# A fused conditional layer and recurrence: the setup laid out anew, and VectorE's side work cut in halves and moved to other steps

### What is the reference?

```python
# x (32, 512, 512) fp32: batch, time, features; cond (32, 512); W0, Wx, Wh (512, 512); bias (512)
ys = cond / sqrt(512)
d = rsqrt(einsum('bi,io->bo', ys * ys, W0 * W0) + 1e-8)
x = x + einsum('bsi,io->bso', x * ys[:, None, :], W0) * d[:, None, :]    # layer 0
xw = x @ Wx + bias                                                     # layer 1
h = cond
for t in range(512):
    h = tanh(xw[:, t] + h @ Wh)
    out[:, t] = x[:, t] + h
```

### What does the change do?

In the setup GpSimd no longer writes scaled copies of the weights; VectorE makes each low part straight from the raw weight, its scale and the high part, in four pieces per chunk. The variance products come ahead of the high ones, with products of zeros between them, and the first products go in three passes (high, x's low part, the weight's low part). x1 of block 0 is summed on VectorE. The setup's chains of one-column operations are interleaved with other work. The products of block 1 begin at step 3 of block 0. In all blocks VectorE's transposes and the scaling of layer 0's result are cut in two halves, and the tables put them in other steps, ahead of h's low part (EARLY) or behind it (LATE); GpSimd's order and ScalarE's tables change too.

```diff
+        HALF = STEPS // 2
-        TURN_OUT_AT = {TURN_LAST_AT: 3, 7: 0, 10: 1, 13: 2}
-        SCALE_OUT_AT = {2: 0, 4: 1, 6: 2, 8: 3}
-        TURN_IN_AT = {0: 0, 1: 1, 3: 2, 9: 3}
-        X_ABS_AT = {0: 0, 3: 1, 5: 2, 6: 3}
-        X_SCALE_AT = {1: 0, 2: 1, 4: 2, 10: 3}
-        X1_HIGH_AT = {3: 0, 5: 1, 7: 2, 9: 3}
+        SUM_AT = {0: (3, 1), 3: (0, 0), 4: (0, 1), 7: (1, 0), 9: (1, 1), 11: (2, 0), 12: (2, 1), 15: (3, 0)}
+        TURN_OUT_EARLY_AT, TURN_OUT_LATE_AT = {1: (3, 0), 7: (0, 1), 10: (1, 0), 14: (2, 1)}, {1: (3, 1), 5: (0, 0), 10: (1, 1), 13: (2, 0)}
+        SCALE_OUT_EARLY_AT, SCALE_OUT_LATE_AT = {2: (0, 0), 4: (1, 0), 5: (1, 1), 6: (2, 0), 8: (3, 0)}, {2: (0, 1), 6: (2, 1), 8: (3, 1)}
+        LAST_TURN_AT = {0: (2, 1), 3: (3, 0), 9: (3, 1)}
+        TURN_IN_EARLY_AT, TURN_IN_LATE_AT = {11: (0, 0), 12: (0, 1), 13: (1, 0), 15: (2, 0)}, {14: (1, 1)}
+        X_ABS_AT = {0: 0, 1: 1, 3: 2, 7: 3}
+        X_SCALE_AT = {0: 0, 1: 1, 2: 2, 10: 3}
+        X1_HIGH_AT = {3: 0, 6: 1, 8: 2, 9: 3}
         XS_HIGH_AT = {8: 0, 11: 1, 13: 2, 14: 3}
         XW_OUT_AT = {12: 0, 13: 1, 14: 2, 15: 3}
+        FIRST_UNITS_AT = {3: (0, 1), 4: (2, 3), 5: (4, 5), 6: (6,), 7: (7,)}
...
GpSimd, blocks 1 and later:
                 if turn:
-                    scale_in(i + 2, 0, par)
+                    for grp in range(3):
+                        scale_in(i + 2, grp, par)
                 if prod:
                     x1_sum(i + 1, 0, 1 - par)
-                if turn:
-                    scale_in(i + 2, 1, par)
-                if prod:
                     x1_low(i + 1, 0, 1 - par)
                     x1_sum(i + 1, 1, 1 - par)
-                if turn:
-                    scale_in(i + 2, 2, par)
-                if prod:
+                    x1_sum(i + 1, 2, 1 - par)
                     x1_low(i + 1, 1, 1 - par)
-                    x1_sum(i + 1, 2, 1 - par)
-                    x1_low(i + 1, 2, 1 - par)
-                    x1_sum(i + 1, 3, 1 - par)
                 if turn:
                     xs_low(i + 2, 0)
                 if prod:
+                    x1_low(i + 1, 2, 1 - par)
+                    x1_sum(i + 1, 3, 1 - par)
                     x1_low(i + 1, 3, 1 - par)
                 if turn:
                     scale_in(i + 2, 3, par)
...
VectorE, halves:
+                ts = slice(grp * GROUP + half * GROUP // 2, grp * GROUP + (half + 1) * GROUP // 2)
+                v.transpose(x_t[:, n % 2, :, ts, :].rearrange("p c t b -> p t c b"),
+                            x_rows[:, n % 2, ts]).then_inc(x_turned, 1)
...
+                ts, at = slice(half * HALF, (half + 1) * HALF), slice(half * HALF * B, (half + 1) * HALF * B)
+                v.tensor_tensor(zd[:, m % 2, at].rearrange("p (t b) -> p t b", t=HALF),
+                                mm_ps[m][:, at].rearrange("p (t b) -> p t b", t=HALF), over_time(zd_factor[:, m, :], HALF),
                                 ALU.mult).then_inc(zd_ready, 1)
...
VectorE, setup:
+            def low_part(w, w_raw, w_hi, w_lo, k, hi_ready, ready):
+                dve.wait_ge(hi_ready, k + 1)
+                for m in range(FC):
+                    part, rows = slice(m * P, (m + 1) * P), w_raw[:, k, :].rearrange("p (q m f) -> p m q f", q=NQ, m=FC)
+                    v.scalar_tensor_tensor(out=w_lo[:, k, part].rearrange("p (q f) -> p q f", q=NQ), in0=rows[:, m],
+                                           scalar=ups[:, w:w + 1], in1=w_hi[:, k, part].rearrange("p (q f) -> p q f", q=NQ),
+                                           op0=ALU.mult, op1=ALU.subtract).then_inc(ready, 1)
...
+            def setup_layer1():
+                dve.wait_ge(bound_part, 6)
+                for m in range(FC):
+                    scale_out(0, m, 0)
+                    scale_out(0, m, 1)
+                    if m < 3:
+                        scale_step(WH, m)
+                    x1_sum(m)
...
+                for k in range(FC):
+                    wx_low(k)
+                    if k < 3:
+                        bound(1, k)
...
                 for k in range(FC):
                     wh_low(k)
+                    bound(1, 3 + k)
+                bound(1, 7)
+                first_scale(1)
+                for grp in range(NG):
+                    turn_whole(1, grp)
...
TensorE:
             def first_layer0():
                 for k in range(FC):
                     variance_part(k)
+                    if k == 2:
+                        setup_max_sum(W0)
+                pe.wait_ge(xs_hi_ready, NG)
+                for k in range(FC):
                     pe.wait_ge(w0_hi_ready, k + 1)
-                    high_products(k, w0_hi, xs_hi)
+                    for m in range(FC):
+                        mm(mm_ps[m][:], w0_hi[:, k, cols(m)], xs_hi[:, k, :], start=(k == 0), stop=False)
...
+                    if i_is(i, 0):
+                        for u in FIRST_UNITS_AT.get(s, ()):
+                            layer0_unit(1, u)
```

More of the change, by code:

```diff
@@ L127, in cond_resid_kernel @@
         ones, zeros = sb("ones", [P, P], BF16), sb("zeros", [P, 2 * P], FP16)
[L128 to L134, removed]
+        cond_up_t, ys_unit, zd_factor = (sb(n, [P, FC, B]) for n in ("cond_up_t", "ys_unit", "zd_factor"))
+        ys_first = [sb(f"ys_first{n}", [P, FC, B]) for n in range(2)]
+        COND, W0, WX, WH, XB = range(5)
+        quad_in, quad_out = ([sb(f"{n}_{w}", [P, SQ]) for w in ("cond", "w0", "wx", "wh", "x")]
+                             for n in ("quad_in", "quad_out"))
+        w_abs = {w: sb(f"w_abs{w}", [P, FC]) for w in (W0, WX, WH)}
         x_abs, x_max, x_exp = sb("x_abs", [P, NG]), sb("x_max", [P, 1]), sb("x_exp", [P, 2], I32)
@@ L351, in block_body @@
[L351 to L354, removed]
+                    scale_first(0)
+                    scale_first(1)
+                    xs_low(1, 0)
+                    scale_first(2)
+                    xs_low(1, 1)
+                    scale_first(3)
+                    xs_low(1, 2)
+                    xs_low(1, 3)
+                    return
+                if i_is(i, 0):
+                    x1_sum(1, 0, 1)
+                    x1_low(1, 0, 1)
+                    x1_sum(1, 1, 1)
+                    x1_sum(1, 2, 1)
+                    scale_in(2, 0, 0)
+                    x1_low(1, 1, 1)
+                    x1_low(1, 2, 1)
+                    x1_sum(1, 3, 1)
+                    scale_in(2, 1, 0)
+                    x1_low(1, 3, 1)
+                    xs_low(2, 0)
+                    scale_in(2, 2, 0)
+                    scale_in(2, 3, 0)
@@ L399, in link, with scale_step @@
                 dve.wait_ge(dve_done, done[0])
[L402 to L411, removed]
+            def scale_step(w, k):
+                if k:
+                    dve.wait_ge(scale_part[w], k)
+                c = slice(w, w + 1)
+                if k == 0:
+                    if w == COND:
+                        dve.wait_ge(cond_ready, 1)
+                        v.tensor_reduce(quad_in[w][:, 0:1], cond_t[:].rearrange("p c b -> p (c b)"), AX.X, ALU.max,
+                                        apply_absolute_value=True).then_inc(scale_part[w], 1)
+                    elif w == W0:
+                        dve.wait_ge(w_abs_done[w], FC // 2)
+                        dve.wait_ge(w0_half_max, 1)
+                        v.tensor_reduce(quad_in[w][:, 0:1], w_abs[w][:, 0:3], AX.X, ALU.max).then_inc(scale_part[w], 1)
+                    else:
+                        dve.wait_ge(w_abs_done[w], FC)
+                        v.tensor_reduce(quad_in[w][:, 0:1], w_abs[w][:], AX.X, ALU.max).then_inc(scale_part[w], 1)
+                if k == 1:
+                    v.transpose(quad_out[w][:], quad_in[w][:]).then_inc(scale_part[w], 1)
+                if k == 2:
+                    v.tensor_reduce(maxima[:, c], quad_out[w][:], AX.X, ALU.max).then_inc(scale_part[w], 1)
+                if k == 3:
+                    dve.wait_ge(max_summed[w], 1)
+                    v.tensor_single_scalar(exps[:, c], max_ps[w].bitcast(I32), 23,
+                                           op=ALU.logical_shift_right).then_inc(scale_part[w], 1)
+                if k == 4:
+                    v.tensor_scalar(exps[:, c], exps[:, c], 32.0, None, ALU.max).then_inc(scale_part[w], 1)
+                if k == 5:
+                    v.tensor_scalar(ups[:, c].bitcast(I32), exps[:, c], -268.0, -float(1 << 23), ALU.add,
+                                    ALU.mult).then_inc(scale_part[w], 1)
+                if k == 6:
+                    v.tensor_scalar(downs[:, c].bitcast(I32), exps[:, c], -14.0, float(1 << 23), ALU.add,
+                                    ALU.mult).then_inc(scale_part[w], 1)
@@ L437, in bound @@
                 if k == 7:
+                    dve.wait_ge(scale_part[WX], DOWN_PART)
                     v.tensor_scalar(xw_down[:, n:n + 1], x_down[:, n:n + 1], wx_down, None, ALU.mult).then_inc(bound_part, 1)
[L440 to L445, removed]
```

(234 more changed lines are left out.)

378 lines of the change are left out of this document (147 added, 231 removed).

### What did one profiled run look like?

One profiled execution on the slowest core, in us unless ns is written; L12 is line 12 of the kernel. 1 busy time (PEld: TensorE's weight loads), 2 busy tenths in 40 slices (PEclk: granted clock), 3 DMA queues, 4 the chain that ended last, 5 costly groups with the idle time before them and its releaser, 6 DMA issues.

```text
span 1201.6 us, 48079 instructions
## 1 busy us (share of the span) xinstructions
PE 1173.4 (98%) x19680; PEld 785.1 (65%) x19680; DVE 984.7 (82%) x4037; ACT 750.7 (62%) x2853; POOL 629.1 (52%) x520
## 2 busy tenths in 40 slices
PE   8689999999999999999999999999999999999997
PEld 6256666666666666666666666666666666666664
DVE  6678888888888888888888888888888888888777
ACT  5566666666666666666666666666666666665542
POOL 3755446555545655554565554565555456555420
PEclk8899999999999999999999999999999999999999
DMA  9013233213233312323321332332232333121012
GB/s 203 19 28 72 56 72 73 54 38 73 58 69 73 72 42 51 72 55 73 72 62 43 60 72 56 73 73 49 46 70 62 66 72 72 42 50 38 20 37 54
DMA packets 140187, 73.40 MB, mean 61 GB/s; under 512 B 7232, under 2 KB 138432, under 8 KB 139968
## 3 DMA queue, kind: packets, MB, share of 16 engines
q1 hardware_dynamic: 139040, 70.22, 26.7%
q10 hardware_dynamic: 928, 0.13, 0.1%
HBM read 36.77 MB, written 33.55 MB: 59 GB/s over the span
## 4 chain that ended last, share of the span: by engine, by line
PE 94%; DVE 2%; issue 1%; POOL 1%; ACT 1%; DVEq 0%; ACTq 0%; POOLq 0%
PE rec_ps L1030 22%; PE mm_ps L923 18%; PE mm_ps L925 18%; PE mm_ps L924 18%; PE rec_ps L1011 17%; DVE pre_hi L629 1%; PE mm_ps L879 1%; PE mm_ps L931 1%; POOL x L327 1%; PE h_ps L891 0%; POOL xw L327 0%; DVE pre L637 0%; ACT h_parts L757 0%; DVE x_lo L528 0%; POOL x L317 0%
## 5 line engine op out<-in xcount | busy, mean ns | idle before, releaser
L757 ACT ACTIVATE h_parts<-pre 128x64 f16<-128x64 f32 x1024 | 253.8, 248 | 416.5 <-DVE pre L637 416.5
L629 DVE SCALAR_TENSOR_TENSOR pre_hi<-rec_ps,downs,xw 128x64 f32<-128x64 f32 x1022 | 243.2, 279 | 150.4 <-PE rec_ps L1030 111.6
L1011 PEld LDWEIGHTS rec_ps<-h_parts,wh_lo 128*128 128x128 f16 x8192 | 279.3, 96 | 128.9 <-ACT h_parts L757 15.3
L1030 PE MATMUL rec_ps<-h_parts,wh_hi 128*128 128x64 f16 x8192 | 326.1, 193 | 1.1 <-issue 0.9
L1011 PE MATMUL rec_ps<-h_parts,wh_lo 128*128 128x32 f16 x8192 | 286.4, 176 | 2.3 <-DVE x_exp L427 1.3
L1030 PEld LDWEIGHTS rec_ps<-h_parts,wh_hi 128*128 128x128 f16 x8192 | 268.0, 98 | 3.8 <-issue 1.2
L303 POOL TENSOR_TENSOR xs<-x_t,ys_unit 128x512 f32<-128x512 f32 x124 | 158.4, 1277 | 208.4 <-ACT x_t L738 208.4
L637 DVE SCALAR_TENSOR_TENSOR pre<-rec_ps,downs,pre_hi 128x64 f32<-128x64 f32 x1022 | 238.4, 275 | 0.0
L309 POOL TENSOR_TENSOR xs_lo<-xs,xs_hi 128x512 f16<-128x512 f32 x126 | 146.9, 1166 | 169.5 <-ACT xs_hi L717 169.4
L646 DVE TENSOR_TENSOR h_parts<-h_ps,h_parts 128x64 f16<-128x64 f32 x1022 | 184.1, 209 | 39.8 <-ACT h_ps L758 30.9
L758 ACT ACTIVATE h_ps<-pre 128x64 f32<-128x64 f32 x1024 | 212.7, 208 | 0.0
(11 more groups left out here) (112 smaller groups left out, 1051.4 us busy)
## 6 DMA issues: line engine op xcount, KB each, us to landing
out_dram<-y_rows SPq DMA_DIRECT2D x252, 128.0 KB, 2.4
x_rows<-in_x_dram SPq DMA_DIRECT2D x124, 256.0 KB, 5.6
x_rows<-in_x_dram SPq DMA_DIRECT2D x8, 128.0 KB, 3.7
w_raw<-in_L_cond_weight_dram SPq DMA_DIRECT2D x8, 128.0 KB, 4.7
wh_raw<-in_L_cond_Wh_dram SPq DMA_DIRECT2D x4, 256.0 KB, 7.0
wx_raw<-in_L_cond_Wx_dram SPq DMA_DIRECT2D x4, 256.0 KB, 10.0
out_dram<-y_rows SPq DMA_DIRECT2D x4, 64.0 KB, 1.7
out_dram<-y_rows SPq DMA_DIRECT2D x6, 32.0 KB, 1.6
```

Of the source, the lines that this page charges most:

```text
L629: v.scalar_tensor_tensor(out=pre_hi[:, HALVES[half]], in0=rec_ps[half][:, :, 0, 0:B], scalar=first_down[:] if i_is(n, 0) else wh_down, in1 ...
L757: a.activation(h_parts[:, HALVES[half], 0, :], pre[:, HALVES[half]], ACT.Tanh).then_inc(h_hi_ready[half], 1)
L1011: mm(rec_ps[half][:, m % 2, 1, 0:B], wh_lo[:, k, cols(m)], h_parts[:, k, 0, :], start=(m % 2 == 0 and k == 0), stop=False, skip_group_chec ...
L1030: last = mm(rec_ps[half][:, m % 2, :, 0:B], wh_hi[:, k, cols(m)], h_parts[:, k, :, :], start=False, stop=(m % 2 == 1 and k == FC - 1), ski ...
```

### What were the times without the change?

| what | before |
| --- | --- |
| median of 3 runs | 1204.5 us (1204.26 to 1205.18) |
| the profiled execution, its span | 1203.41 us, 1201.6 us |
| TensorE matmul busy | 1173.4 us (98%) |
| VectorE busy | 984.7 us (82%) |
| ScalarE busy | 750.7 us (62%) |
| GpSimd busy | 629.1 us (52%) |
| shares of the chain that ended last | TensorE 94%, VectorE 2%, issue 1%, GpSimd 1%, ScalarE 1% |
| granted TensorE clock, 20 to 30 us | 0.50 |
| granted TensorE clock, 80 to 1180 us | 1.00 |
| TensorE busy from 40 to 45 us | 0.16 us of 5 |

### Did it help?

Change in run time: +2.6%.

The changed kernel takes 1235.98 us (median of 4 runs, 1234.88 to 1237.04) where the kernel before took 1204.38 us in the same session: ratio 1.0261, 95% interval 1.0244 to 1.0279. It is slower by 31.6 us. The profiled execution has a span of 1235.2 us; it is the slowest of the four, so the two traces lie 33.6 us apart, 2 us more than the medians.

The account below looks back on a forecast made before the run. TensorE was taken to set the pace, held by late VectorE or ScalarE work. From 1204.5 us, minus 7 for setup, plus 48 for 29 blocks at net 1.65 us, came 1245; it predicted 1243 us, range 1194 to 1259.

Parts of the forecast that it names:

- The larger wait: Step 9 of steady blocks: ScalarE waits for three GpSimd operations, ends at 623.4, tanh due 621.8; about 1.45 us lost.
- The smaller wait: Steady blocks, from step 2: GpSimd scales before summing x1's first chunk; ScalarE waits and the tanh loses about 0.7 us.
- The strongest other way: Steady blocks: GpSimd early enough, waits don't hold the tanh, both gains stand, 1182 us; faster by over 0.2%: chance 0.24.
- VectorE's halves: Steady blocks: halves free h's low part; about eleven of 16 steps gain 0.045 us, 0.5 us a block.
- The setup: Program start: GpSimd's weight scaling leaves the path, block 1's input work moves; 10 us earlier, 7 us net.
- the second term: Setup: a longer block 0 takes back 3 us of the 10 us gained.

Follow-up runs that it names:

- the kernel with both moves: Changed kernel with xs's low part behind x1's fourth sum and x1's first sum ahead of the third scaling in GpSimd's list: 1176.63 us.
- the five other kernels with the same setup: The follow-up kernels, each the changed kernel with one or two edits: 1195.55, 1218.2, 1176.63, 1195.25 and 1223.13 us.

### Why the forecast of a slower kernel was right, and which terms were off

The forecast was 1243 us with a range of 1194 to 1259; the changed kernel took 1236 us against 1204.4 us.

**The main cause.** GpSimd's new order in the steady blocks puts work with time to spare ahead of work that ScalarE wants soon, and ScalarE's list puts what waits for that work ahead of the recurrence's tanh. With two moves in GpSimd's list put back, and all else of the change kept, the kernel took 1176.6 us, 59.4 us less. So 59 us were lost by the order and 27 us won by the rest; the measured loss of 31.6 us is the difference.

**The larger wait, forecast at 1.45 us a block.** The step was: at step 9 ScalarE stands before x1's fourth high part until GpSimd has done xs's low part, x1's third low part and the fourth sum in a row. In the trace of the changed kernel these take 1.16, 1.11 and 1.24 us, ScalarE stands 2.52 us, and the two steps concerned take 5.77 us in place of 4.32, so 1.45 us. That the figure agrees to the hundredth is luck: the forecast's own times (ScalarE done at 623.4 us, the tanh due at 621.8) make the tanh 1.6 us late, and it wrote 1.45 without saying why. In the trace the tanh is 1.56 us late, and the step after it takes 2.05 us in place of 2.16, which gives 0.11 back; the forecast has no such term. With xs's low part moved behind the sum, and that alone, the kernel took 1195.6 us, 40.4 us less; 29 x 1.45 is 42 us.

**The smaller wait, forecast at 0.7 us a block.** The step was: the third scaling of the next input stands ahead of x1's first sum, and ScalarE stands before that chunk's high part and then makes an absolute sum before the tanh. In the trace the tanh of step 4 is 0.72 us late and the step after it again 0.11 us short, so the two steps took 0.61 us more than without it (4.93 in place of 4.32). With the sum moved ahead of the scaling, and that alone, the kernel took 1218.2 us, 17.8 us less; 29 x 0.61 is 17.7 us. So the places that the forecast read from the lists and the durations of the trace before were right in both waits.

**Why a late high part costs so much.** ScalarE is only 60% busy, but it runs its list in order: while it stood 2.52 us before the fourth high part, the tanh behind it stood too, though VectorE's additions for it began at 636.16 us and took 0.47, and the tanh came at 638.03. Two ways lead from GpSimd's lateness to the end: when ScalarE made that high part one step later, the tanh was on time, and TensorE stood 0.82 us for the low part in its own products (a step of 3.16 us in place of 2.19); the kernel took 1223.1 us, so only 12.9 us came back, where removing the delay itself brought 40.4. The place in ScalarE's list was thus not the cause by itself.

**GpSimd's durations.** A sum of 512 columns took GpSimd 1.27 us; in the changed setup VectorE makes the same sum with a scaling in it in 0.75 us, and a product of two inputs of 512 columns, xs from x_t, takes 1.27 us on GpSimd and 0.68 on VectorE. The Trainium skill, GPSIMD Engine Reference, section 3.1 (Elementwise — side-by-side cycle accounting), puts an addition of two inputs of 2048 columns on GpSimd at 1.96 times VectorE's time. The trace agrees nearly: 1.27 against 0.68 us is 1.9.

**The strongest other way, that GpSimd would be early enough.** The forecast gave a faster kernel a chance of 0.24, if the two waits did not hold the tanh. That did not happen: the places of GpSimd's operations were those taken from the trace of before. The 1182 us that the forecast named for that case, however, is near what the kernel with both moves took (1176.6 us).

**VectorE's halves, forecast at 0.5 us a block.** The step was: h's low part, which TensorE's second group of products waits for, stands behind 0.7 us of side work, and halves leave that gap empty. In the kernel before, the twelve steps of a block with an undivided transpose or scaling ahead of h's low part took 2.21 us (the first, at the seam, 2.24) and steps 12 and 14, without one, 2.16 us. The chain of before has the second group in a step without (first row) and in one with it (second row):

```profile
598.59 0.47 PE rec_ps L1030 x16
603.08 0.52 PE rec_ps L1030 x16
```

After, nearly all steps take 2.16 us and the group 0.47. The 14 steps inside a block gave 0.50 us, as forecast; the seam between two blocks (the last step and the first) gave 0.20 us more, 4.36 us in place of 4.56, which the forecast had left out. Over 29 blocks that is 20 us; the forecast had 15, over 30 blocks. With the halves of five steps put back ahead of h's low part, the kernel without the waits took 18.6 us more and just those steps grew to 2.27 us, or 2.35. What helps is thus the place of half the work behind h's low part. The cut alone costs: two halves held h's low part 0.66 us, one whole piece 0.60. No run puts the whole pieces back, so the 0.045 us a step is read from the step times of the two traces. The Trainium skill, Vector Engine (DVE) Microarchitecture Reference, section 5.2 (Measured stream behaviour on trn2), gives about 75 ns per instruction beside the rate, measured on streams of 32-bit integers. The trace agrees, with 0.06 us for the second instruction.

**The setup, forecast at 7 us net.** It gave 4.7 in the two traces: the first tanh came 11.0 us sooner (10 forecast), and block 0 took 6.3 us more (3 forecast). The forecast had no working for either, so the 10 is luck, and the second term was mis-sized. The 11.0 is itself uncertain: in the five other kernels with the same setup the first tanh came at 55.3 to 55.7 us and not at 57.3. Their granted clock was 1.00 from 10 to 20 us and the changed kernel's trace has 0.83 there, which fits the later start but isn't shown to be its cause. One thing that the forecast doesn't name has changed in the setup: from 20 to 30 us TensorE was busy all 10 us at a granted clock of 0.50 before and 8.55 us at 1.00 after, with products of zeros now between the first ones. How much of the 11 us comes from this was not tried. Steps 0 to 2 of block 0 have no large products any more and take 2.4 us each all the same, while the products left out of them still have to be done: steps 3 to 5 take 4.82, 3.46 and 3.45 us. At half the clock the second group of the recurrence's products took 1.01 us in steps 0 to 2 (62.89 us), where it takes 0.63 at full clock (608.63 us), so the 2.4 us hold for half the clock; no run shows these steps at full clock. In the trace the granted clock is 0.50, 1.2 GHz, from 57 to 64 us, after 7 us without one matmul (50 to 57 us); its mean is 0.67 from 64 to 67.5, where it rises while TensorE is busy throughout, and 1.00, 2.4 GHz, after that. The windows of the changed kernel (columns: stretch, its us, then busy us and count of TensorE, its weight loads, VectorE, ScalarE and GpSimd, then granted clock, DMA share and GB/s):

```profile
50.00:57.00 7.00, 0.00 (x0) 0.00 (x0) 3.26 (x11) 2.16 (x4) 7.00 (x7) 0.69 0.62 135
57.00:64.00 7.00, 4.72 (x97) 4.25 (x98) 5.07 (x23) 6.01 (x23) 1.93 (x2) 0.50 0.10 16
64.00:67.50 3.50, 3.50 (x12) 1.38 (x11) 1.76 (x9) 1.92 (x6) 0.00 (x0) 0.67 0.02 5
67.50:75.00 7.50, 7.50 (x110) 4.58 (x108) 4.66 (x21) 3.13 (x13) 2.25 (x2) 1.00 0.00 0
```

How the 6.3 us divide between the products' later start and the clock was not tried, nor was the setup put back alone; its share is read from the two traces.

**The sum as it came.** Per block +0.61 + 1.45 - 0.70 = +1.36 us, 39 us over 29 blocks; setup and block 0 -4.7; the last two blocks about -1. That is 34 us between the traces. The forecast's terms were +48 and -7, 41 us, which made 1245 us; it then said 1243 without a reason. The terms lay 7 us too high: the gain of the halves and the seam was 0.70 us a block and not 0.5 (6 us over 29 blocks), the waits were 2.06 us a block and not 2.15 (3 us), the last two blocks gave 1 us, and the setup's smaller gain took 2 us of that back. Errors of opposite sign thus met in the total; the ways in which the two waits arise, which make up most of it, were as forecast.

### What carries over to other kernels?

An engine that is half idle can still set the time if its list is in the wrong order: for each operation put side by side when its input is there, when its result is wanted, and what stands between them in that engine's list, with durations from the trace. Ask above all what stands in front of the recurrence's own operation on each engine, because a wait ahead of it that lasts beyond the time at which it is due becomes its wait; the 0.89 us that ScalarE still stood with both moves ended in time and cost nothing. Before a change with gains and a loss in one is thrown away, look for the wait that ends last: moving one line of the order here made a kernel 0.7% faster than before out of one 2.6% slower, and moving two made it 2.2% faster.

### What did the runs show that was not expected?

- An operation of VectorE cut in two with both halves ahead of h's low part cost more than the undivided one did in the kernel before: 0.11 us lost per step against 0.045 us.
- The step after a late tanh is 0.11 us shorter than others (2.05 us in place of 2.16): a late step costs a little less than its delay.
- The seam between blocks, where the first step waits for the last result of the products, shrank by 0.20 us a block (4.56 to 4.36 us for the last step and the first), which no term of the forecast held. No run divides it between the edits that reach these steps.
